# The last attention group takes its queries in two halves, and the first half's rows are prepared for the feed-forward inside the group's last units

### Which function is being tuned?

```python
x = x + jnp.tanh(g_xattn[0]) * attention(layernorm(x), ctx, ctx, mask, Wq, bq, Wk, bk, Wv, bv)   # 16 heads of 32
x = x + jnp.tanh(g_ffn[0]) * ffn(layernorm(x), m1, m2, mb, w1, w2, b2)
# attention: 4 x 1024 queries, 4 x 2048 keys, width 512
scores = q @ k.T / sqrt(32) - 10000.0 * (1.0 - mask)
h = softmax(scores) @ v
# ffn: 32 blocks of 64 hidden columns
lr = xf @ m1                                    # 512 -> 64
mask_logits = lr @ m2 + mb                      # (rows, 32, 64)
quant_mask = argmax(mask_logits, axis=-1)       # one column of each block
mid = (xf @ w1)[that column]; relu = max(mid, 0)
res = relu @ (w2 row of that column) + b2
```

### What was edited?

The last group walks over all keys twice, first with queries 0 to 255 and then with 256 to 511. A unit of it still makes 8 score blocks of one bank each, but a bank now holds two key tiles x 256 queries, so each matmul of scores, values and key sums is 256 columns wide instead of 512 and there are twice as many. The first half's head outputs and sums are complete after four of the eight units. The last four units then carry, between their own instructions, the denominators, turned heads, residual, layer norm and turned rows of tile 0 and most of those of tile 1 (`early`); `between` holds what is left of tile 0 after the last exponential. The fourth score bank of the last group becomes the bank for the early work. The layer norm's root is done on VectorE with an integer guess and three Newton steps instead of ScalarE's Sqrt, GpSimd's and ScalarE's preparation of m2 is cut into four pieces, and the 32 + 5 filler transposes on TensorE are gone. Rows x1, xn and their f16 parts lie in the V buffer, in the columns that the last group does not read.

```diff
--- before.py
+++ after.py
...
     SLOT_BANK = SCORE_RING
-    LAST_RING = SCORE_RING + 1
-    SCORE_BANKS = (2, 0, 1, 3)
-    LAST_SCORE = SCORES * PAIRS * (GROUPS - 1)
-    assert LAST_SCORE % SCORE_RING == 0
+    SCORE_BANKS = (2, 0, 1)
...
-        pool.wait_ge(exp_done, SCORES * UNITS)
+            if quad == QUADS - 2:
+                pool.wait_ge(scores_ready, SCORES * (SECOND_HALF + 1))
+                pool.wait_ge(m2_loaded, 16 * 2)
+                pool.wait_ge(m2_hi, 1)
+                pool.wait_ge(pool_summed, 3 * quad + 3)
+                mask_low(0)
+                mask_low(1)
+                pool.wait_ge(m2_low_ready, 2)
+        pool.wait_ge(pv_done, 2 * (UNITS - 2) + 1)
+        pool.wait_ge(dve_summed, 2 * (UNITS - 2) + 1)
         pool.wait_ge(pool_summed, 3 * QUADS - 1)
-        pool.wait_ge(m2_loaded, 16 * 2)
-        pool.wait_ge(m2_hi, 1)
-        rows = slice(DL, 2 * DL)
-        by_n = lambda t: t[rows, :].rearrange("p (q n) -> p q n", n=N)
-        pool.tensor_tensor(m2_1[rows], by_n(m2_f), by_n(m2_2), ALU.subtract).then_inc(m2_ready, 1)
...
+        preset(pool)
+        mask_low(2)
+        mask_low(3)
...
+                copy_o(u // PAIRS - 1, u)
+            if u == SECOND_HALF:
+                copy_o(GROUPS - 1, u, queries_of(0))
...
+        feed.between()
         act.wait_ge(m2_loaded, 16 * 2)
-        act.activation(m2_1[0:DL], m2_f[0:DL, :].rearrange("p (q n) -> p q n", n=N), ACT.Copy).then_inc(m2_ready, 1)
-        act.activation(warm[:], ident[:, 0:1], ACT.Sqrt)
-        copy_den(slice(0, P))
-        copy_o(GROUPS - 1, (slice(0, P), slice(P, N)))
-        copy_den(slice(P, N))
-    def vector(dve):
+        act.wait_ge(scores_ready, SCORES * (SECOND_HALF + 1))
+        mask_top(0)
+        mask_top(1)
+        copy_o(GROUPS - 1, UNITS, queries_of(1))
+        mask_top(2)
+        mask_top(3)
...
-            if p == 0 and jj == 0:
+            if (p == 0 or u == SECOND_HALF) and jj == 0:
                 if g > 0:
-                    dve.wait_ge(sum_copied, g)
+                    dve.wait_ge(sum_copied, g + (u == SECOND_HALF))
                 dve.tensor_copy(total, terms).then_inc(dve_summed, 1)
...
                         add(u - 1, jj)
+                        if u >= SECOND_HALF:
...
-                copy_sum(u // PAIRS - 1)
+                copy_sum(u // PAIRS - 1, u)
+            if u == SECOND_HALF:
+                copy_sum(GROUPS - 1, u)
+            if u == LAST_UNIT + 2:
+                earlier_denominators()
...
         add(UNITS - 1, 0)
-        copy_sum(GROUPS - 1)
-    def tensor(pe):
+        copy_sum(GROUPS - 1, UNITS)
+        feed.between()
...
-            if n >= LAST_SCORE + LAST_RING:
-                pe.wait_ge(exp_done, n - LAST_RING + 1)
-            elif n >= LAST_SCORE + SCORE_RING:
-                pe.wait_ge(slot_free, len(LATER))
-            elif n >= SCORE_RING:
+            if n >= SCORE_RING:
                 pe.wait_ge(exp_done, n - SCORE_RING + 1)
+            if g == GROUPS - 1:
+                for kt in range(2):
+                    tile = key_tile(u, jj, kt)
+                    last = by_columns(banks[:, score_bank(n), kt * HQ:(kt + 1) * HQ],
+                                      lambda cols: K[0:ROWS, h, tile // ST, g, tile % ST * P + cols.start:tile % ST * P + cols.stop],
+                                      Q[0:ROWS, g, h, queries_of(half_of(u))])
+                last.then_inc(scores_ready, 1)
+                return
             at = j % ST * P
...
+            if g == GROUPS - 1:
+                begins, ends = (u - LAST_UNIT) % HALF_UNITS == 0, (u - LAST_UNIT) % HALF_UNITS == HALF_UNITS - 1
+                for kt in range(2):
+                    for h in range(HG):
+                        last = pe.matmul(banks[h * W:(h + 1) * W, O_BANK, queries_of(half_of(u))],
+                                         V[:, key_tile(u, jj, kt), g * P + h * W:g * P + (h + 1) * W],
+                                         probs[u % 2, jj][:, h, kt * HQ:(kt + 1) * HQ],
+                                         start=(begins and jj == 0 and kt == 0), stop=(ends and jj == 1 and kt == 1))
+                last.then_inc(pv_done, 1)
+                return
...
+        def sum_half(half, terms, heads_of, start, stop):
+            for kt in range(2):
+                for h in heads_of:
+                    tile, row = 2 * kt + h % 2, GROUPS - 1 + h // 2
+                    last = pe.matmul(banks[tile * W:(tile + 1) * W, DEN_BANK, queries_of(half)], selector[:, row, :],
+                                     terms[:, h, kt * HQ:(kt + 1) * HQ], start=start, stop=stop)
+            return last
...
-            last = sum_keys(g, quad_sum[quad % 2], range(pool_heads(g)), quad == 0, False)
+            if g == GROUPS - 1:
+                half, ends = quad % QUADS_OF // 2, quad % 2 == 1
+                if not ends:
+                    pe.wait_ge(den_copied, half + 1)
+                last = sum_half(half, quad_sum[quad % 2], range(HG // 2), not ends, False)
+                if ends:
+                    pe.wait_ge(sum_copied, g + half + 1)
+                    last = sum_half(half, quad_sum[g % 2], range(HG // 2, HG), False, True)
+                last.then_inc(den_done, 1)
...
                     values(u - 1, q // HG)
+                if u > SECOND_HALF:
+                    feed.early(u - SECOND_HALF, q)
         values(UNITS - 1, 0)
+        values(UNITS - 1, 1)
+        for pair in (range(HG // 2), range(HG // 2, HG)):
+            last = sum_half(1, probs[1, 1], pair, False, False)
+        last.then_inc(den_done, 1)
+        feed.between()
         denominators(QUADS - 1)
-        pe.wait_ge(exp_done, SCORES * UNITS)
-        sum_keys(GROUPS - 1, probs[1, 1], range(HG), False, True).then_inc(den_done, 1)
-        values(UNITS - 1, 1)
     return Stage(sync, gpsimd, scalar, vector, tensor, {
-        "bv_f": bv_f, "bv_scaled": bv_scaled, "x_loaded": x_loaded, "den_done": den_done, "sums": QUADS + 1, "den_copied": den_copied, "o_copied": o_copied, "w_loaded": w_loaded,
...
-    DEN_BANK, WARM_TURNS, SPLIT_TURNS = [0] + [5] * (ST - 1), 32, 5
-    ROWS_BANK = [PREP_BANK, 1]
-    STEPS = 9
-    HEADS_BANK = [MID_BANK + 1, 4] + [PREP_BANK] * (ST - 2)
+    EARLY_BANK, NEWTONS = 3, 3
+    DEN_BANK = [EARLY_BANK] * 2 + [5] * 2
+    HEADS_BANK = [EARLY_BANK] * 2 + [PREP_BANK] * 2
+    ROWS_BANK = [EARLY_BANK] + [PREP_BANK] * 3
+    LR_BANK = [1] + [PREP_BANK] * 3
+    SUMS_BANK = 7
+    STEPS = 7 + 2 * NEWTONS
+    MAGIC = 1597463007.0
     def sb(name, shape, dt):
         return ctx.enter_context(nc.sbuf_tensor(name, shape, dt))
...
-            root, inv, tmp, rstd, var_eps = (small[:, k, s:s + 1] for k in (3, 4, 5, 0, 6))
-            dve.wait_ge(sqrt_done, s + 1)
-            dve.reciprocal(inv, root).then_inc(ln_step, 1)
+            var_eps, half_var, tmp, inv = (small[:, k, s:s + 1] for k in (3, 4, 5, 6))
+            bits, guess = (small[:, k, s:s + 1].bitcast(I32) for k in (5, 6))
+            dve.wait_ge(ln_step, STEPS * s + 4)
+            dve.tensor_scalar(bits, var_eps.bitcast(I32), 1, None, ALU.logical_shift_right).then_inc(ln_step, 1)
             dve.wait_ge(ln_step, STEPS * s + 5)
-            dve.scalar_tensor_tensor(tmp, inv, inv, var_eps, ALU.mult, ALU.mult).then_inc(ln_step, 1)
-            dve.wait_ge(ln_step, STEPS * s + 6)
-            dve.tensor_scalar(tmp, tmp, -0.5, 1.5, ALU.mult, ALU.add).then_inc(ln_step, 1)
-            dve.wait_ge(ln_step, STEPS * s + 7)
-            dve.tensor_tensor(rstd, inv, tmp, ALU.mult).then_inc(ln_step, 1)
-            dve.wait_ge(ln_step, STEPS * s + 8)
-            dve.tensor_scalar(xn[:, s, :], x1[:, s, :], moments[:, 2, s:s + 1], rstd, ALU.subtract, ALU.mult).then_inc(ln_step, 1)
+            dve.tensor_scalar(guess, bits, -1.0, MAGIC, ALU.mult, ALU.add).then_inc(ln_step, 1)
+            for n in range(NEWTONS):
+                dve.wait_ge(ln_step, STEPS * s + 6 + 2 * n)
+                dve.scalar_tensor_tensor(tmp, inv, inv, half_var, ALU.mult, ALU.mult).then_inc(ln_step, 1)
+                dve.wait_ge(ln_step, STEPS * s + 7 + 2 * n)
+                dve.scalar_tensor_tensor(inv, tmp, 1.5, inv, ALU.add, ALU.mult).then_inc(ln_step, 1)
+            dve.wait_ge(ln_step, STEPS * (s + 1) - 1)
+            dve.tensor_scalar(xn[s].rearrange("p (a b) t -> p a b t", a=2), x1[s].rearrange("p a (b t) -> p a b t", t=P), moments[:, 2, s:s + 1], inv, ALU.subtract, ALU.mult).then_inc(ln_step, 1)
         def xT_lo(s):
-            dve.wait_ge(prep_hi, prep_number(s, AT_XT) + 1)
-            dve.tensor_tensor(xT_l[:, :, s * P:(s + 1) * P], banks[:, PREP_BANK, :].rearrange("p (k t) -> p k t", t=P),
-                              xT_h[:, :, s * P:(s + 1) * P], ALU.subtract).then_inc(prep_free, 1)
-        def first_lo():
...
-        preset()
-        denominators(range(1))
-        scaled_heads(0)
-        residual(0)
...
+        def early(v, jj):
+            if (v, jj) == (1, 1):
```

(159 more changed lines are left out.)

325 lines of the change are left out of this document (153 added, 172 removed).

### What does the profiler show before the change?

The page is one execution under the profiler, slowest core; times in us unless marked ns, Lnnn a source line. Parts: engine busy times, 40 slices in busy tenths (PEclk is TensorE's granted clock), DMA queues, the critical chain, the costliest instruction groups (busy, mean ns, idle before and its releaser), DMA issues.

```text
span 404.1 us, 8402 instructions; the slowest of 8 cores (401.5 to 404.1 us)
## 1 busy us (share of the span) xinstructions
PE 381.0 (94%) x3327; PEld 160.0 (40%) x3327; DVE 326.3 (81%) x637; ACT 222.3 (55%) x388; POOL 276.0 (68%) x139
## 2 busy tenths in 40 slices
PE   0999999999989999999999999999899998999996
PEld 0454433343333334344333333343274444445443
DVE  2856999999979999999899999657568999695541
ACT  4365343754427777787777877999921323221210
POOL 1083386999956999999989999999922564342530
PEclk9999999999999999999999999999999999999999
DMA  7789999989994830230006000460001141323130
GB/s 212 247 242 232 281 182 326 311 270 310 337 337 140 236 106 2 83 129 2 2 2 210 2 2 2 105 208 5 28 0 23 31 80 26 78 54 78 28 78 26
DMA packets 41271, 51.06 MB, mean 126 GB/s; under 512 B 20096, under 2 KB 29968, under 8 KB 40976
## 3 DMA queue, kind: packets, MB, share of 16 engines
q1 hardware_dynamic: 36592, 33.74, 31.2%
q0 software_dynamic: 4608, 16.78, 13.1%
q10 hardware_dynamic: 32, 0.00, 0.0%
HBM read 29.11 MB, written 9.44 MB: 95 GB/s over the span
## 4 chain that ended last, share of the span: by engine, by line
PE 54%; DVE 18%; POOL 7%; DMA 7%; ACT 6%; SPq 5%; issue 3%; ACTq 0%; DVEq 0%; POOLq 0%
PE banks L1028 15%; PE banks L1086 9%; PE banks L145 7%; PE banks L147 7%; PE banks L146 7%; SPq L334 5%; DVE maxima L964 3%; ACT arena L928 3%; DVE banks L535 3%; DMA arena<-in_w 3%; PE banks L644 2%; POOL arena L877 2%; DVE arena L1445 2%; DMA K_stack<-V 2%; PE banks L1092 2%
## 5 line engine op out<-in xcount | busy, mean ns | idle before, releaser
L928 ACT ACTIVATE arena<-banks 128x512 f32<-128x512 f32 x256 | 135.0, 611 | 29.0 <-PE banks L1028 28.2
L1028 PE MATMUL banks<-Q_stack,K_stack 98*32 98x512 f16 x1024 | 101.5, 381 | 0.7 <-ACT arena L928 0.3
L964 DVE TENSOR_REDUCE maxima<-banks 128x1 f32<-128x512 f32 x144 | 92.7, 686 | 7.0 <-PE banks L1028 7.0
L535 DVE CUSTOM_DVE_ANT_0 banks<-banks,arena 128x512 f32<-128x512 f32 x112 | 73.8, 725 | 5.6 <-PE banks L693 5.4
L1086 PE MATMUL banks<-arena,V 128*32 128x512 f32 x512 | 72.0, 594 | 0.7 <-ACT arena L910 0.7
L1028 PE MATMUL banks<-K_stack,Q_stack 97*32 97x512 f16 x576 | 65.5, 383 | 1.5 <-DVE maxima L964 0.7
L1252 POOL TENSOR_TENSOR arena<-arena 128x512 f16<-128x512 f32 x15 | 27.8, 1855 | 55.2 <-ACT arena L1309 41.9
L982 DVE TENSOR_TENSOR banks<-banks,arena 128x512 f32<-128x512 f32 (+1 forms) x59 | 48.3, 819 | 11.6 <-ACT arena L928 11.4
L877 POOL TENSOR_TENSOR arena<-arena 128x1536 f32<-128x1536 f32 (+1 forms) x16 | 51.2, 3198 | 6.7 <-ACT arena L928 6.6
L1028 PEld LDWEIGHTS banks<-Q_stack,K_stack 98*32 98x32 f16 x1024 | 32.3, 95 | 56.3 <-ACT arena L928 40.2
L882 POOL TENSOR_TENSOR arena<-arena 128x1536 f32<-128x1536 f32 (+1 forms) x16 | 51.1, 3193 | 2.3
(11 more groups left out here) (143 smaller groups left out, 536.7 us busy)
## 6 DMA issues: line engine op xcount, KB each, us to landing
arena<-in_w POOLq DMA_DIRECT2D x16, 512.0 KB, 11.2
w_spilled<-arena POOLq DMA_DIRECT2D x16, 512.0 KB, 8.8
K_stack<-w_spilled SPq DMA_DIRECT2D x6, 1024.0 KB, 8.4
arena<-in_ctxT SPq DMA_DIRECT2D x8, 512.0 KB, 9.0
K_stack<-arena SPq DMA_DIRECT2D x32, 128.0 KB, 7.2
K_stack<-V SPq DMA_DIRECT2D x16, 128.0 KB, 7.2
arena<-w_spilled SPq DMA_DIRECT2D x2, 1024.0 KB, 13.3
arena<-in_WkT SPq DMA_DIRECT2D x2, 512.0 KB, 5.6
```

The costliest lines, as they stand in the source:

```text
L535: dve.tensor_tensor_reduce(out=bank, in0=bank, in1=mask_b[:, c * N:(c + 1) * N], scale=1.0, scalar=LOWEST, op0=ALU.add, op1=ALU.max, accum ...
L928: act.activation(probs[u % 2, jj][:, h, :], banks[:, score_bank(SCORES * u + q), :], ACT.Exp).then_inc(exp_done, 1)
L964: dve.tensor_reduce(maxima[:, g, column:column + 1], bank, AX_X, ALU.max).then_inc(slot_free, 1)
L1028: last = pe.matmul(bank[at:at + W], left(slice(at, at + W)), right, start=True, stop=True)
```

### How fast was the old version?

| | before |
|---|---|
| time, median of 3 | 408.54 us (406.74 to 410.56) |
| profiled execution, its own time | 406.03 us |
| its span (slowest core) | 404.1 us |
| TensorE busy | 381.0 us, 94% |
| VectorE busy | 326.3 us, 81% |
| ScalarE busy | 222.3 us, 55% |
| GpSimd busy | 276.0 us, 68% |
| chain that ended last | PE 54%, DVE 18%, POOL 7%, DMA 7%, ACT 6% |
| granted TensorE clock | 0.999 to 1.0 on all cores |

### Faster or slower?

Change in run time: +1.3%.

| | before | after |
|---|---|---|
| time, median of 4 runs each, side by side | 408.06 us (406.74 to 410.56) | 412.53 us (412.33 to 413.47) |
| ratio, 95% interval | | 1.0126 (1.0088 to 1.0165) |
| profiled execution, its own time | 406.03 us | 412.33 us |
| its span (slowest core) | 404.1 us | 410.5 us |
| TensorE busy, matmuls | 381.0 us, 3327 | 379.7 us, 3710 |

What follows compares the result with a forecast made beforehand. The exponentials' pace bounds the last group, then a handover in which no engine is full. About 6 us gained in the handover against some 2 us lost in the last group: net 4 less, 404.5 us, between 398.5 and 412.5.

Steps and rivals of the forecast that it cites:

- What bounds the kernel, and that the handover is paid at the end: Exponentials' pace bounds the last group, then a handover with no engine full; the second argmax's gain should reach the end.
- The handover's gain of 6 us: After the last exponential: first product 4 to 5 us later instead of 11.75, second argmax 16 instead of 22.2.
- The work behind the last exponential: Late VectorE work in the handover: one addition, one copy and the low half of the rows, some 3 to 4 us.
- the forecast's 16: Handover: the second argmax starts 16 us after the last exponential instead of 22.2, no longer behind tile 1's norm.
- The last group, 2 us slower: Half-width matmuls, twice as many, and three score banks instead of four: ScalarE waits some 2 us more for scores.
- Its rival, a half-width matmul as long as a full one: Last group: TensorE pays 16 us more, exponentials lose about 10: 413 us; chance of slower by over 1%: 0.20.

### Why was the prediction wrong?

The prediction was 404.5 us, a gain of 4; the kernel took 412.53 us against 408.06, a ratio of 1.0126. The prediction's sum had two terms: about 6 us gained in the handover between the last exponential and the feed-forward, about 2 us lost in the last group.

**What bounds the kernel, and that the handover is paid at the end: right.** Edits that brought the third argmax 2.6 to 5.6 us closer to the last exponential made the part from the first group's output to the end shorter by 2.7 to 5.3 us.

**The handover's gain of 6 us: this step failed, and it is the main cause.** The first product did move up, from 11.75 to 8.60 us after the last exponential (forecast 4 to 5), but the second argmax only from 22.23 to 21.24 (forecast 16), and the third from 25.99 to 25.07. Two waits that the change itself brings took most of the rest, and the work left behind the last exponential was sized too small:

- *VectorE held up by GpSimd.* The prediction put tile 0's norm into the last units because VectorE had idle time there, 11.4 us of waiting for exponentials (read from a window that begins 13 us before the last group; in the group itself it was 9.9). But GpSimd adds up keys in those same units, and steps of the norm that read two tensors from SBUF stood still beside it: a one-column step of 0.22 us took 2.23 us and ended at 298.30 us, GpSimd's addition at 298.29. An addition of VectorE with one input in PSUM kept its 1.22 us beside GpSimd. So the chain of small steps ran past the last exponential, TensorE waited 3.60 us for the normed rows, and the first product came late. With GpSimd kept still there (its additions of the last two units cut to one column per head, so that most of these keys are left out of the sums, and its pieces of m2 put off), the first product started 5.66 us after the last exponential, and the part to the end was 2.9 us shorter (410.13 us, ratio 1.0041). Rewriting the small steps in a form with one tensor input and per-row scalars only passed the wait on: they took 0.27 us beside GpSimd, and the next operation, 128x512, took 2.02 us instead of 0.55 (411.49 us, ratio 1.0075). The Trainium skill, "SBUF — State Buffer", section "Who interferes with whom", states that a VectorE instruction with two SBUF inputs contends with a GpSimd instruction that reads SBUF, and that whichever issues first holds the shared ports for the whole instruction; the trace agrees, as the held-up step and GpSimd's addition ended 0.01 us apart.
- *The first argmax put behind a reciprocal.* The change has VectorE make the reciprocals of tiles 2 and 3 before the first argmax, and TensorE makes their denominators only after the second item's product. VectorE kept to that order and waited 3.15 us with the argmax's input ready. The prediction read the new first product and carried its gain straight to the argmax, without reading what stands between them on VectorE's own list. With the argmax moved ahead and nothing else changed, it came 14.02 us after the last exponential instead of 17.31, and the kernel took 410.49 us (1.0051).
- *The work behind the last exponential.* The prediction counted one addition, one copy and the low half of the rows on VectorE, 3 to 4 us. With GpSimd kept still, VectorE worked there without a break for 5.6 us: two additions (1.23 and 1.22 us), the residual of tile 1 (0.74), its statistics (0.69), the copy (1.23) and the low half (0.68). The second addition and tile 1's two operations were missing from the sum, 2.7 us.

With both waits taken out (GpSimd kept still, the argmax first) the kernel took 407.25 us, 0.9996 of the time before (0.9968 to 1.0024), so the two waits cost 5.2 us of the part to the end, about the whole measured loss. The second argmax then came 15.82 us after the last exponential. That this is the forecast's 16 is in part luck: the first product came at 5.68 us, not at 4 to 5, and the way from it to the second argmax was about as much shorter than forecast.

**The last group, 2 us slower: right in size.** It took 32.94 us instead of 30.49. With nothing changed in the kernel before but the fourth score bank taken away, it took 32.63 us; the exponentials then come every 545 ns instead of every 499 ns. So the missing bank is enough for the loss. That it is the same loss in both kernels is not shown: the changed kernel is 0.3 us quicker than the three-bank one up to the middle of the group and 0.6 us slower in the last 24 of its 64 exponentials, beside which the work moved up for tiles 0 and 1 runs. That it would run at the old pace if it kept a fourth bank was not tried. The prediction's waits here (16.0 us of TensorE, 3.2 of ScalarE) were again those of the window that begins 13 us too early; in the group itself they were 11.7 and 1.0. Its rival, a half-width matmul as long as a full one, gave 413 us (412.5 by its own terms). It so named a time near the measured one by a cause that the trace refutes: 16 half-width matmuls took 0.44 us, 27.5 ns each. Its 64 ns for a full-width one are not the quotient of its row, which is 1.21 / 14 = 86 ns; 64 come out if the last one's 0.38 us are taken off and the rest is shared among 13.

**A third term that the prediction did not have, of about 2 us, is only partly settled.** With the two waits out, the part from the first group's output to the end was 2.5 us shorter than before the change in the median of the cores, and yet the time was only equal, because the slowest core sets it. Three things met on the slowest cores:

- *A later entry into attention.* The first group's output came at up to 175.89 us, against 172.05 before. A small table that VectorE now builds at the entry also meets GpSimd (1.20 us instead of 0.16), and TensorE then waits up to 1.5 us. With this table moved away that wait was gone and the output came by 172.58 us, but the kernel alone took 412.26 us (1.0116), no clear gain; together with the other two edits it took 406.88 us (0.9964, 0.9930 to 0.9998) against 407.25 us without it, and the intervals overlap.
- *Pauses of TensorE in the last group* that end with no other engine's work. In the changed kernel's own trace there is one, of 0.15 us on one core, but in its variants they reach 1.5 us; before, there is none. They came where a load of TensorE's instructions started late (12.1 to 13.75 us after the group's beginning instead of 11.3 to 12.0). That the late load causes them is likely and not tested.
- *A lowered clock of TensorE behind the last exponential.* With both waits out, the second argmax came 17.4 and 17.5 us after the last exponential on the two cores whose clock fell there, and 15.7 to 15.9 us on the other six.

In that kernel's profiled execution the two slowest cores had the first output 1.8 and 1.6 us later than the slowest core before. From there to the end they took 230.66 and 230.98 us instead of the median 229.53, one with a pause of 1.52 us, the other with the lowered clock. How much each is worth in the time stays open, as does the 0.69 us more from the third argmax to the end.

### What carries over to other kernels?

Idle time of an engine is not room for a chain of small dependent steps if another engine holds what they need: read what runs beside each planned step, and whether both read the same memory, before you count it as hidden. When work is moved up, follow its gain along each engine's own instruction order to the operation that matters; one early instruction whose input comes late holds back everything behind it. And when a buffer is given up to make room, price that alone: here one bank of four cost more in its group (2.1 us) than the handover gained (0.9).

### What did the runs show of the hardware?

- A VectorE operation on a single column with two inputs in SBUF (0.22 us) took 2.23 us when it met GpSimd's addition of 128x1024, and ended with it. VectorE's own addition of 128x1024 with one input in PSUM took 1.22 us beside such an addition, and 1.23 us with GpSimd kept still. In a form with one tensor input and per-row scalars the same step took 0.27 us beside such an addition, but a 128x512 operation of that form took 2.02 us instead of 0.55.
- Score matmuls with 32-column weights cost 27.5 ns each at 256 columns (16 in 0.44 us, their weight loads in between). Twice as many of half the width took the same time: 16 in 0.61 us, against 0.60 us for 8 of 512 columns.
- TensorE's granted clock fell to a mean of 0.66 over 5 us, so to its level of 1.2 GHz for a part of them, after a wait of 3.60 us in the handover. The windows of the slowest core, with busy time of PE, PEld, DVE, ACT and POOL, then PEclk, DMA share and GB/s:

```profile
295.00:300.00 5.00, 1.40 (x27) 0.82 (x20) 4.72 (x11) 1.60 (x4) 4.57 (x5) 1.00 0.16 52
300.00:305.00 5.00, 4.69 (x51) 2.02 (x49) 4.93 (x6) 0.60 (x1) 2.25 (x2) 0.66 0.01 3
305.00:310.00 5.00, 4.82 (x43) 2.43 (x44) 3.19 (x17) 2.62 (x6) 0.00 (x0) 1.00 0.00 0
```

  It cost little here: the first product waited for VectorE (L1499), which was busy 4.93 us of that window. Where VectorE was ready earlier (both waits out), the second argmax was some 1.7 us later on cores whose clock fell.
- TensorE paused by 0.1 to 1.5 us, with no other engine's work ending the wait, in 26 of the 64 core traces of the changed kernel and its seven variants, and in none of the 16 of the kernel before and its three-bank form. 25 of the 26 are the traces in which a 16 KB load of instructions started more than 12.0 us after the group's beginning. No run tested this.
